# Windowed attention: the loop over chunks written out, with constant waits and addresses

## Chip, cores and metric

One core of one Trainium2 chip. The metric is the device time of one launch in microseconds; lower is better. TensorE does the matrix products, VectorE, ScalarE and GpSimd the element work, and SyncE issues DMAs. Each engine runs its own instruction stream, and the streams meet at semaphores.

## The reference, cut to what matters

```python
# x: (2, 2048, 256) float32
mod = (silu(c) @ wmod).reshape(2, 6, 1, 256)
sa, ca, ga, sb, cb, gb = ...                    # ga, gb kept at least 0.25 in size
h = layernorm(x) * (1 + ca) + sa
q, k, v = h @ Wq, h @ Wk, h @ Wv                # 16 heads of 64
scores = q @ k.T / sqrt(64), kept where i - 64 <= j <= i
x = x + ga * (softmax(scores) @ v) @ Wo         # the first attention: the stage changed
h = layernorm(x) * (1 + cb) + sb
x = x + gb * ffn(h)                             # latent attention, then 8 experts, top 2: not changed
```

## The kernel before

The first attention works in 8 chunks of 512 tokens, four to a sequence, and each chunk in 8 slots, one for each pair of heads. A slot projects k and q of its own pair and some of the values, and does scores and softmax of the pair before, transposes of the pair two before, the product with the values three before, and the output projection four before; the pipeline runs on across chunk boundaries. In a chunk's slots 1 to 7 the layernorm and transposes of the next chunk are done. Products are taken as three products of high and low halves (`hi`, `lo`). Chunks 0 and 7 are written out; chunks 1 to 6 are one hardware loop (`Fori`), in which semaphore targets and some addresses are computed from the loop counter in registers. Each `need` is a wait; `apart=True`, and every wait of SyncE, is followed by an increment of a semaphore `carrier` that nobody waits for, a separate instruction that takes up the wait. The stages behind (`latent_attention`, `experts`) start when this one has ended.

Of the kernel before, what the change touches and what calls it, by code (L numbers as in the profile page):

```python
# [24 lines left out]
NB = 2  # L25
# [3 lines left out]
CT = CH // P  # L29
NC = SEQ // CH  # L30
NG = NB * NC
# [24 lines left out]
START = 1  # L56
# [110 lines left out]
def windowed_attention(nc, sems, A, x1, mv2):  # L167

    with ExitStack() as ctx:
# [6 lines left out]
        mask = sb("mask", [P, NC, KW], BF16)  # L176
        mask0 = sb("mask0", [P, KW], BF16)
        bc = sb("bc", [P, 3, NB, D], F32)


        with ExitStack() as c2:
# [7 lines left out]
            row = lambda j, b: bc[:, j, b, :] if j < 3 else late[:, j - 3, b, :]  # L189
# [46 lines left out]
            def _(pool):  # L236
# [17 lines left out]
        xa = sb("xa", [P, CT, D], F32)  # L254
        xr = sb("xr", [P, CT, D], F32)
# [7 lines left out]
        mv_now = sb("mv_now", [P, CT, 2], F32)  # L263
# [22 lines left out]
        S = {n: sems.take("wa_" + n) for n in names}  # L286

        PER = dict(x=16, xr=16, bn=CT, ag=CT, nwt=3, var=1, sd=1, rs=1, xn=CT, hm=CT, h=CT, hT=KD, hhi=KD, hlo=KD,
                   vp=2 * CT, vhi=2 * CT, vlo=2 * CT, vhalo=32, s=2 * HP, ttr=HP * CT, exp=HP * CT, rc=HP * CT,
                   pn=HP * CT, t=HP * CT, thi=HP * CT, tlo=HP * CT, pv=2 * HP, oc=2 * HP, oa=2 * HP, ohi=HP, olo=HP, wo=HP,  # L290
                   pq=HP, pk=HP, qhi=HP, qlo=HP, khi=HP, klo=HP, krest=HP, ksave=HP,
                   mask=1, res1=CT, res2=CT, out=16, bn2=CT, ag2=CT, mvc=1)
# [5 lines left out]
        SLOTS = HP  # L298
# [9 lines left out]
        def counts(eng, g):  # L308

            def need(name, n, apart=False):  # L310
                if isinstance(g, int) and g * PER[name] + n <= 0:
                    return
                eng.wait_ge(S[name], START + g * PER[name] + n)
                if apart or eng is nc.sync:
                    eng.sem_inc(S["carrier"], 1)
            return need

        def chunks(eng, begin, slot):

            begin(counts(eng, 0), 0)  # L320
            for w in range(SLOTS):
                slot(counts(eng, 0), counts(eng, 1), 0, w, lambda i: i >= 0, True)
            with eng.Fori(1, NG - 1) as g:
                for w in range(SLOTS):
                    slot(counts(eng, g), counts(eng, g + 1), g, w, lambda i: True, True)
            for w in range(SLOTS):
                slot(counts(eng, NG - 1), None, NG - 1, w, lambda i: True, False)
            for w in range(4):
                slot(counts(eng, NG), None, NG, w, lambda i: i < 0, False)

        def of_batch(g, row):

            b = (g >> (NC.bit_length() - 1)) & (NB - 1)
            return bc[:, row, bass.ds(b, 1), :].rearrange("p o d -> p (o d)")

        BLOCKS = [(0, WIN, 0)] + [(WIN + KW * t, KW if t < CT - 1 else P, P * t) for t in range(CT)]

        @block.sync
        def _(sp):
            def load_x(nxt, m):  # L340
                nxt("hT", 0)
                sp.dma_start(xa[:], A["x"][:, bass.ds(m * CT, CT), :]).then_inc(S["x"], 16)

            def load_residual(need, g):
                need("out", 0)
                need("bn2", 0)
                sp.dma_start(xr[:], A["x"][:, bass.ds(g * CT, CT), :]).then_inc(S["xr"], 16)

            def value_halo(need, part):
                need("pv", 8 * part - 8)  # L350
                need("vhalo", 16 * part)
                sp.dma_start(v_st[WIN:P, 0, 8 * part:8 * part + 8, :].bitcast(F32),
                             v_st[WIN:P, CT, 8 * part:8 * part + 8, :].bitcast(F32)).then_inc(S["vhalo"], 16)

            def store(need, g):
                need("res2", 0)
                sp.dma_start(x1[:, bass.ds((g - 1) * CT, CT), :], xr[:]).then_inc(S["out"], 16)

            load_x(counts(sp, 0), 0)
            sp.wait_ge(S["init"], INIT)  # L360
            load_x(counts(sp, 1), 1)
            value_halo(counts(sp, 0), 0)
            value_halo(counts(sp, 0), 1)
            load_residual(counts(sp, 0), 0)
            with sp.Fori(1, NG - 1) as g:
                load_x(counts(sp, g + 1), g + 1)
                value_halo(counts(sp, g), 0)
                value_halo(counts(sp, g), 1)
                store(counts(sp, g), g)
                load_residual(counts(sp, g), g)  # L370
            value_halo(counts(sp, NG - 1), 0)
            value_halo(counts(sp, NG - 1), 1)
            store(counts(sp, NG - 1), NG - 1)
            load_residual(counts(sp, NG - 1), NG - 1)
            store(counts(sp, NG), NG)
            sp.wait_ge(S["out"], START + 16 * NG)

# [156 lines left out]
        def _(dve):  # L534
# [74 lines left out]

            def first_mask(need, g):  # L610
                need("ttr", 0)
                nc.vector.tensor_copy(mask0[:], mask[:, bass.ds(g & (NC - 1), 1), :].rearrange("p o d -> p (o d)")).then_inc(S["mask"], 1)
                need("mask", 1)

            def residual(need, g, t):
# [18 lines left out]

            def keep_variances(need, g):
                need("ag2", 0)
                nc.vector.tensor_copy(mv2[:, bass.ds((g - 1) * CT, CT), :], mv_now[:]).then_inc(S["mvc"], 1)

            def begin(need, g):
                moments(need)  # L640
# [7 lines left out]
            def slot(need, nxt, g, w, live, more):  # L648
                if live(w - 1):
                    ttr(need, w - 1, 0)  # L650
                if w == 4 and live(-1):
                    residual(need, g, 1)
                if live(w - 2):
                    t_lo(need, w - 2, 0)
                if live(w - 1):
                    ttr(need, w - 1, 1)
                if live(w - 3):
                    o_add(need, w - 3, 0)
                if live(w - 1):
                    recip(need, w - 1, 0)  # L660
                if live(w):
                    k_lo(need, w)
                if live(w - 2):
                    t_lo(need, w - 2, 1)
                if w == 4 and live(-1):
                    residual(need, g, 2)
                if live(w - 1):
                    ttr(need, w - 1, 2)
                    recip(need, w - 1, 1)
                if w == 4 and live(-1):  # L670
                    residual(need, g, 3)
                if live(w - 1):
                    ttr(need, w - 1, 3)
                if w == 0 and live(0):
                    first_mask(need, g)
                if more and w == 1:
                    moments(nxt)
                if more and w == 2:
                    variances(nxt)
                if more and w == 3:  # L680
                    inverse_roots(nxt)
                if more and w == 4:
                    normalise(nxt)
                if w == 5 and live(-1):
                    residual_moments(need, 0)
                    residual_moments(need, 1)
                if w == 6 and live(-1):
                    residual_variances(need, g)
                if w == SLOTS - 1 and live(-1):
                    keep_variances(need, g)  # L690
                if live(w - 2):
                    t_lo(need, w - 2, 2)
                if live(w):
                    q_lo(need, w)
                if more and w == SLOTS - 1:
                    h_lo(nxt, 0)
                if live(w - 2):
                    t_lo(need, w - 2, 3)
                if live(w - 3):
                    o_add(need, w - 3, 1)  # L700
                if more and w == SLOTS - 1:
                    h_lo(nxt, 1)
                if live(w - 1):
                    recip(need, w - 1, 2)
                if live(w):
                    for n in VALUES[w][:1]:
                        v_lo(need, n)
                if live(w - 1):
                    recip(need, w - 1, 3)
                if live(w):  # L710
                    for n in VALUES[w][1:]:
                        v_lo(need, n)
                if live(w - 3):
                    o_lo(need, w - 3)
                if w == 5 and live(-1):
                    residual_moments(need, 2)
                    residual_moments(need, 3)
                if w == 3 and live(-1):
                    residual(need, g, 0)
# [1372 lines left out]
```

## Time and profile before

| | |
|---|---|
| time, median of 3 runs | 2295.86 us (2287.61 to 2310.41) |
| profiled execution, its own time | 2291.21 us |
| its span | 2289.5 us |
| mean granted TensorE clock | 0.943 |
| instructions | 48706 |
| busy: PE, PEld | 2007.7 us (88%), 1746.1 us (76%) |
| busy: DVE, ACT, POOL | 1665.3 (73%), 1458.0 (64%), 870.3 us (38%) |

PE is a TensorE matmul, PEld a TensorE weight load, DVE VectorE, ACT ScalarE, POOL GpSimd, SP SyncE. Busy times leave out register, branch and semaphore instructions. The granted clock is a share of full speed. Every time of a stretch is counted from the start of the span. The first attention's chunks lie at about 60 to 925 us; the copy of the mask that opens a chunk starts at 67.7 us in chunk 0, at 164.9 in chunk 1, the first of the loop, at 694.4 in chunk 6, the last of the loop, and at 799.4 in chunk 7.

### The profile page before, as it was taken

To read this page: it belongs to the slowest core of one execution; us is meant where nothing else is said; L and a number is where in the kernel's file an instruction comes from. 1 tells how busy PE (TensorE), PEld (TensorE's weight loads), DVE (VectorE), ACT (ScalarE), POOL (GpSimd) and SP (SyncE) were. 2 spreads that over 40 slices of the span, in tenths; PEclk is the share of its full clock that TensorE was granted. 3 is DMA by queue.
4 is the path that set the end of the run, shared out by engine and by line. 5 is a ranking of instruction groups with operands and counts; after the bars stand their busy time and mean duration, and the time that the engine had idled before them with its cause. 6 is when DMAs were issued, how large, how long until landed. Compare 5 with 4: busy or idle time off the path is not lost. (4 is left out here: it accounts for less than half of the span.)

```text
span 2289.5 us, 48706 instructions
## 1 busy us (share of the span) xinstructions
PE 2007.7 (88%) x13983; PEld 1746.1 (76%) x13983; DVE 1665.3 (73%) x4189; ACT 1458.0 (64%) x3617; POOL 870.3 (38%) x1569
## 2 busy tenths in 40 slices
PE   2889898989889898479999999899999978779997
PEld 1677777777777777358888888688988867568886
DVE  3567777777677666578888887688888857634668
ACT  2567676766767666248888886588887843335452
POOL 2243434334243433004544552154545434460505
PEclk7899999999999999689999999999999985989998
DMA  3100000000010000610000000000000012143645
GB/s 124 29 15 15 25 14 24 23 20 19 19 33 6 24 15 10 240 64 1 0 0 0 0 0 0 1 1 0 0 0 0 0 49 83 56 159 112 196 130 162
DMA packets 66377, 95.42 MB, mean 42 GB/s; under 512 B 7472, under 2 KB 56496, under 8 KB 66096
## 3 DMA queue, kind: packets, MB, share of 16 engines
q1 hardware_dynamic: 60080, 76.97, 10.4%
q0 software_dynamic: 6144, 16.79, 2.2%
q8 instruction: 50, 0.82, 0.2%
q14 instruction: 103, 0.84, 0.1%
HBM read 51.00 MB, written 38.54 MB: 39 GB/s over the span
## 5 line engine op out<-in xcount | busy, mean ns | idle before, releaser
L398 POOL TENSOR_SCALAR wa_prob<-wa_prob,wa_rinv 128x192 f32<-128x192 f32 x512 | 242.5, 489 | 520.6 <-DVE wa_rinv L567 520.6
L1098 ACT CAST la_pThi<-la_b_t 128x512 fp32r<-128x512 f32 x512 | 292.9, 588 | 139.1 <-PE la_b_t L1414 131.0
L1169 DVE TENSOR_TENSOR la_pTlo<-la_b_t,la_pThi 128x512 fp32r<-128x512 f32 x520 | 346.7, 684 | 42.8 <-ACT la_pThi L1098 40.3
L1037 POOL TENSOR_SCALAR la_prob<-la_prob,la_rinv,la_level 128x1024 f32<-128x1024 f32 x256 | 305.6, 1205 | 77.6 <-DVE la_rinv L1280 77.6
L1271 DVE TENSOR_REDUCE la_nmax<-la_b_s 128x1 f32<-128x1024 f32 x256 | 311.4, 1217 | 22.8 <-PE la_b_s L1403 22.8
L1414 PE MATMUL la_b_t<-la_ident,la_prob 128*128 128x128 f32 x2048 | 302.8, 276 | 12.0 <-DVE la_pTlo L1169 5.7
L1111 ACT ACTIVATE la_prob<-la_b_s,la_nmax 128x1024 f32<-128x1024 f32 x256 | 288.4, 1127 | 7.6 <-DVE la_nmax L1271 5.7
L1414 PEld LDWEIGHTS la_b_t<-la_ident,la_prob 128*128 128x128 f32 x2048 | 234.5, 141 | 63.7 <-DVE la_pTlo L1169 36.1
L1423 PE MATMUL la_b_o<-la_pThi,la_v_st 128*128 128x256 f32 x1024 | 270.0, 297 | 0.0
L1423 PE MATMUL la_b_o<-la_pTlo,la_v_st 128*128 128x256 f32 x1024 | 254.4, 282 | 0.0
L1403 PE MATMUL la_b_s<-la_khi,la_q_now 128*128 128x512 f32 x512 | 220.4, 430 | 13.5 <-ACT la_prob L1111 13.5
L458 ACT ACTIVATE wa_prob<-wa_prob,wa_nmax 128x192 f32<-128x192 f32 x512 | 229.1, 451 | 4.6 <-DVE wa_nmax L559 4.4
L1403 PE MATMUL la_b_s<-la_klo,la_q_now 128*128 128x512 f32 x512 | 203.8, 398 | 0.0
L1423 PEld LDWEIGHTS la_b_o<-la_pThi,la_v_st 128*128 128x128 f32 x1024 | 194.2, 190 | 2.7
L1423 PEld LDWEIGHTS la_b_o<-la_pTlo,la_v_st 128*128 128x128 f32 x1024 | 194.1, 190 | 2.6
L559 DVE CUSTOM_DVE_ANT_0 wa_prob<-wa_b_s,wa_mask 128x192 f32<-128x192 f32 x512 | 160.0, 349 | 39.7 <-PE wa_b_s L778 22.9
L788 PE MATMUL wa_b_t<-wa_ident,wa_prob 128*128 128x128 f32 x512 | 134.0, 288 | 14.9 <-issue 14.8
L1031 POOL TENSOR_TENSOR la_part<-la_rsum,la_level 128x2 f32<-128x2 f32 x128 | 25.0, 195 | 304.5 <-ACT la_level L1119 304.5
L536 DVE TENSOR_TENSOR wa_pT1lo<-wa_b_t,wa_pT1hi 128x384 fp32r<-128x384 f32 x128 | 71.1, 556 | 85.1 <-ACT wa_pT1hi L465 82.8
L536 DVE TENSOR_TENSOR wa_pT0lo<-wa_b_t,wa_pT0hi 128x384 fp32r<-128x384 f32 x128 | 70.8, 553 | 81.3 <-ACT wa_pT0hi L465 79.3
L789 PE MATMUL wa_b_t<-wa_ident,wa_prob 128*128 128x128 f32 x512 | 128.5, 277 | 0.0
L778 PEld LDWEIGHTS wa_b_s<-wa_kk,wa_qq 64*128 64x128 f32 x1536 | 95.7, 188 | 36.1 <-issue 30.2
(318 smaller groups left out, 5330.2 us busy)
## 6 DMA issues: line engine op xcount, KB each, us to landing
x_sorted<-la_zeros SPq DMA_DIRECT2D x10, 1024.0 KB
ex_arena<-x_sorted SPq DMA_DIRECT2D x80, 128.0 KB, 2.4
y_sorted<-ex_arena SPq DMA_DIRECT2D x80, 128.0 KB
ex_arena<-in_experts SPq DMA_DIRECT2D x9, 768.0 KB, 4.1
wa_xa<-in_x SPq DMA_DIRECT2D x8, 512.0 KB, 5.2
wa_v_st<-wa_v_st SPq DMA_DIRECT2D x16, 256.0 KB
wa_xr<-in_x SPq DMA_DIRECT2D x8, 512.0 KB, 3.9
x_scratch<-wa_xr SPq DMA_DIRECT2D x8, 512.0 KB, 2.7
```

The lines of the kernel that those rows point to most:

```text
L398: x = nc.gpsimd.tensor_scalar(p, p, rinv[:, r, hd:hd + 1], 1.0, ALU.mult, ALU.mult)
L458: x = nc.scalar.activation(p, p, ACT.Exp, bias=nmax[:, n % RING, hd:hd + 1], scale=-1.0, accum_out=rsum[:, n % RING, hd:hd + 1])
L536: nc.vector.tensor_tensor(out, source, hi.bitcast(F32), ALU.subtract).then_inc(S[sem], 1)
L559: x = nc.vector.tensor_tensor_reduce(prob[:, n % RING, hd, WIN:], b_s[hd][:, SW * (t % 2):SW * (t % 2) + KW], m, -float(DH) ** -0.5, 3.4e3 ...
L1037: nc.gpsimd.tensor_scalar(p, p, rinv[:, h:h + 1], level[:, h, j:j + 1], ALU.mult, ALU.mult).then_inc(S["pn"], 1)
L1098: nc.scalar.copy(pT[0][:, 4 * j:4 * j + 4, h % 2, :], b_t[j % 2][:].rearrange("p (k n) -> p k n", k=4)).then_inc(S["thi"], 1)
L1111: nc.scalar.activation(prob[:, h, HALF * j:HALF * j + HALF], b_s[:, 2 * j:2 * j + 2, :].rearrange("p a n -> p (a n)"), ACT.Exp, bias=nmax[ ...
L1169: return nc.vector.tensor_tensor(out, psum, hi.bitcast(F32), ALU.subtract)
L1271: nc.vector.tensor_reduce(nmax[:, h, j:j + 1], b_s[:, 2 * j:2 * j + 2, :].rearrange("p a n -> p (a n)"), AX.X, ALU.max, negate=True).then_ ...
L1403: x = nc.tensor.matmul(b_s[:, j, :], q_now[:, h, :], kk[w][:, 512 * j:512 * j + 512], start=(w == 0), stop=(w == 1))
L1414: x = nc.tensor.transpose(b_t[j % 2][:, P * (k % 4):P * (k % 4) + P], prob[:, h, P * k:P * k + P], ident[:])
L1423: x = nc.tensor.matmul(b_o[:, 0:2 * P], v_st[:, k, :], pT[w][:, k, :, :].rearrange("p h n -> p (h n)"), start=(k == 0 and w == 0), stop=(k ...
```

## The change

The loop over the chunks is written out in Python for all 8 chunks, so that every wait's target and every address is a constant. The increments of `carrier` are gone, and so are the separate copies of first and last chunk in the source. The order of the work on each engine stays.

```diff
             def need(name, n, apart=False):
-                if isinstance(g, int) and g * PER[name] + n <= 0:
-                    return
-                eng.wait_ge(S[name], START + g * PER[name] + n)
-                if apart or eng is nc.sync:
-                    eng.sem_inc(S["carrier"], 1)
+                if g * PER[name] + n > 0:
+                    eng.wait_ge(S[name], START + g * PER[name] + n)
             return need
 
         def chunks(eng, begin, slot):
             begin(counts(eng, 0), 0)
-            for w in range(SLOTS):
-                slot(counts(eng, 0), counts(eng, 1), 0, w, lambda i: i >= 0, True)
-            with eng.Fori(1, NG - 1) as g:
+            for g in range(NG):
                 for w in range(SLOTS):
-                    slot(counts(eng, g), counts(eng, g + 1), g, w, lambda i: True, True)
-            for w in range(SLOTS):
-                slot(counts(eng, NG - 1), None, NG - 1, w, lambda i: True, False)
+                    slot(counts(eng, g), counts(eng, g + 1), g, w, lambda i: g > 0 or i >= 0, g + 1 < NG)
             for w in range(4):
                 slot(counts(eng, NG), None, NG, w, lambda i: i < 0, False)
 
         def of_batch(g, row):
-            b = (g >> (NC.bit_length() - 1)) & (NB - 1)
-            return bc[:, row, bass.ds(b, 1), :].rearrange("p o d -> p (o d)")
+            return bc[:, row, g // NC, :]
...
-                sp.dma_start(xr[:], A["x"][:, bass.ds(g * CT, CT), :]).then_inc(S["xr"], 16)
+                sp.dma_start(xr[:], A["x"][:, g * CT:(g + 1) * CT, :]).then_inc(S["xr"], 16)
...
             load_x(counts(sp, 0), 0)
             sp.wait_ge(S["init"], INIT)
-            load_x(counts(sp, 1), 1)
-            value_halo(counts(sp, 0), 0)
-            value_halo(counts(sp, 0), 1)
-            load_residual(counts(sp, 0), 0)
-            with sp.Fori(1, NG - 1) as g:
-                load_x(counts(sp, g + 1), g + 1)
+            for g in range(NG):
+                if g + 1 < NG:
+                    load_x(counts(sp, g + 1), g + 1)
                 value_halo(counts(sp, g), 0)
                 value_halo(counts(sp, g), 1)
-                store(counts(sp, g), g)
+                if g > 0:
+                    store(counts(sp, g), g)
                 load_residual(counts(sp, g), g)
...
```

The other loads and stores of SyncE, the copy of the mask and the copy of the variances get constant slices in the same way.

## Rows read from the trace of the kernel before

**Rows 1.** Busy time in stretches of chunks 2 and 3, inside the loop.

A row has the stretch, its length in us, then for each engine the busy us and the instructions (x), and last the granted clock, the DMA share and GB/s. The bounds are starts of a pair's halo copy on GpSimd.

```profile
280.39:291.66 11.27, 11.27 (x91) 9.79 (x92) 9.59 (x35) 8.63 (x28) 4.28 (x12) 1.00 0.00 1
...
348.14:359.50 11.36, 10.11 (x80) 8.32 (x79) 8.58 (x32) 8.56 (x26) 7.08 (x16) 1.00 0.01 1
...
359.50:386.22 26.72, 21.92 (x179) 18.70 (x178) 16.27 (x53) 17.32 (x51) 8.32 (x22) 1.00 0.10 31
```

**Rows 2.** The same stretches outside the loop: chunks 6 to 7, chunk 0, chunk 7.

```profile
782.86:809.17 26.31, 21.84 (x179) 18.68 (x178) 16.32 (x53) 17.25 (x51) 8.36 (x22) 1.00 0.00 1
135.10:146.36 11.26, 10.05 (x80) 8.32 (x79) 8.46 (x30) 8.55 (x26) 7.08 (x15) 1.00 0.01 1
809.17:820.43 11.26, 11.26 (x91) 9.78 (x92) 8.36 (x31) 8.57 (x28) 4.26 (x11) 1.00 0.01 2
```

**Rows 3.** Waits in one loop body, 271 to 377 us (us, times, longest).

```profile
PE wa_b_x L736 <- DVE wa_hTlo L536: 2.7, 1, 2.7
...
DVE wa_prob L559 <- issue: 1.1, 1, 1.1
```

More of the change, by code:

```diff
@@ L341, in load_x @@
                 nxt("hT", 0)
-                sp.dma_start(xa[:], A["x"][:, bass.ds(m * CT, CT), :]).then_inc(S["x"], 16)
+                sp.dma_start(xa[:], A["x"][:, m * CT:(m + 1) * CT, :]).then_inc(S["x"], 16)
             def load_residual(need, g):
@@ L356, in store @@
                 need("res2", 0)
-                sp.dma_start(x1[:, bass.ds((g - 1) * CT, CT), :], xr[:]).then_inc(S["out"], 16)
+                sp.dma_start(x1[:, (g - 1) * CT:g * CT, :], xr[:]).then_inc(S["out"], 16)
             load_x(counts(sp, 0), 0)
             sp.wait_ge(S["init"], INIT)
-            load_x(counts(sp, 1), 1)
-            value_halo(counts(sp, 0), 0)
-            value_halo(counts(sp, 0), 1)
-            load_residual(counts(sp, 0), 0)
-            with sp.Fori(1, NG - 1) as g:
-                load_x(counts(sp, g + 1), g + 1)
+            for g in range(NG):
+                if g + 1 < NG:
+                    load_x(counts(sp, g + 1), g + 1)
                 value_halo(counts(sp, g), 0)
                 value_halo(counts(sp, g), 1)
-                store(counts(sp, g), g)
+                if g > 0:
+                    store(counts(sp, g), g)
                 load_residual(counts(sp, g), g)
[L371 to L374, printed above, removed]
             store(counts(sp, NG), NG)
@@ L611, in first_mask @@
                 need("ttr", 0)
-                nc.vector.tensor_copy(mask0[:], mask[:, bass.ds(g & (NC - 1), 1), :].rearrange("p o d -> p (o d)")).then_inc(S["mask"], 1)
+                nc.vector.tensor_copy(mask0[:], mask[:, g % NC, :]).then_inc(S["mask"], 1)
                 need("mask", 1)
@@ L636, in keep_variances @@
                 need("ag2", 0)
-                nc.vector.tensor_copy(mv2[:, bass.ds((g - 1) * CT, CT), :], mv_now[:]).then_inc(S["mvc"], 1)
+                nc.vector.tensor_copy(mv2[:, (g - 1) * CT:g * CT, :], mv_now[:]).then_inc(S["mvc"], 1)
             def begin(need, g):
```

## The prediction

> Where the change acts, TensorE sets the pace. In the loop a slot from one key halo to the next (280.39 to 291.66 us) takes 11.27 us, and TensorE is busy for all 11.27 of them [rows 1]. Chunks 0 and 7 are already written out with constant waits and addresses, so they show what the change buys. The same slot in chunk 7 takes 11.26 us, again with TensorE full [rows 2]. The slot before a boundary takes 11.36 us in the loop [rows 1] and 11.26 in chunk 0 [rows 2]. VectorE works 1.2 us more in the loop's first slot (9.59 against 8.36) and that costs nothing either. So the register arithmetic ahead of each wait is hidden.
>
> What remains is the way round the loop. The two slots across a boundary take 26.72 us inside the loop [rows 1] and 26.31 us where the loop is left for chunk 7 [rows 2]: 0.41 us. VectorE shows one gap of 1.1 us there that nothing recorded explains [rows 3], probably the jump; TensorE's 2.7 us for the low half of h lies at the same place [rows 3], and I expect most of it to stay, since a dependence ends it.
>
> The sum: 0.41 us at the boundary and about 0.1 us in each of three slots with slack, or 0.7 us a chunk, over six looped chunks 4 us; the entry into the loop perhaps 2 us more. The increments of the carrier semaphore go too, in all eight chunks; chunks 0 and 7 have them, so these rows can't price them, but with TensorE full I give them 0 to 5 us and count 2. Together 8 us of 2296, 0.3%.
>
> The strongest way to the other side is code: six chunks of new instructions must be fetched where one was repeated. If every looped slot caught one stop of the size of that 1.1 us gap on the engine that counts, 48 slots would cost 53 us and the time would be 2349 us; chunks 0 and 7, written out, show no such stops in their slots [rows 2].
>
> I predict 2288 us, between 2270 and 2301. Faster by over 1%: 0.14; within 1%: 0.81; slower by over 1%: 0.05.

## The result, and the profile after

The kernel became slightly slower.

| | before | after |
|---|---|---|
| time, median of 20 runs each | 2295.45 us (2287.61 to 2310.41) | 2307.45 us (2302.95 to 2313.72) |
| ratio to before, 95% interval | | 1.0051 (1.0037 to 1.0065) |
| profiled execution, its span | 2289.5 us | 2308.6 us |
| mean granted TensorE clock | 0.943 | 0.929 |
| instructions | 48706 | 46644 |
| the last halo copy of the first attention starts at | 886.34 us | 904.56 us |

The profiled execution before is one of the shorter ones (2291.21 us) and the one after a longer one (2310.34 us), so their spans lie 19.1 us apart where the medians of 20 lie 12.0 apart. Of the 19.1 us, 18.2 are there when the last pair's halo is copied (the last row, read from the timeline of GpSimd), so the first attention holds nearly all of the loss between these two executions. From the page after, the busy times:

```profile
span 2308.6 us, 46644 instructions
...
PE 2034.1 (88%) x13983; PEld 1766.2 (77%) x13983; DVE 1662.0 (72%) x4189; ACT 1457.2 (63%) x3617; POOL 872.4 (38%) x1569
```

TensorE is busy for 26.4 us more (2034.1 against 2007.7) with the very same 13983 matmuls. VectorE, ScalarE and GpSimd stay within 3.3 us. The same matmuls took longer.

A chunk's slots are counted from 0 to 7; a slot is taken from the start of its pair's halo copy to the next.

Busy time in stretches of the kernel after: slot 1, slot 6, and twice the two slots across a chunk boundary (7 and the next chunk's 0), with the same columns as in [rows 1].

```profile
281.53:292.80 11.27, 11.27 (x93) 9.79 (x91) 9.57 (x35) 8.59 (x27) 4.30 (x12) 1.00 0.01 2
348.96:360.35 11.39, 10.48 (x84) 8.71 (x82) 8.85 (x37) 8.58 (x26) 7.10 (x16) 1.00 0.01 2
360.35:390.82 30.47, 26.00 (x179) 21.99 (x177) 16.61 (x54) 17.15 (x50) 8.45 (x21) 0.83 0.09 27
796.79:827.95 31.16, 26.70 (x179) 22.60 (x177) 16.60 (x54) 17.15 (x50) 8.45 (x22) 0.78 0.00 1
```

The full slot takes 11.27 us as before [rows 1]. The pair of slots across the boundary takes 30.47 us where it took 26.72, and 31.16 where it took 26.31 [rows 2], with the same 179 matmuls. The column before the last two tells why: the granted clock, 1.00 in both pairs before, is 0.83 and 0.78. In the slot before the boundary and the one behind it, separately:

```profile
360.35:378.36 18.01, 13.54 (x74) 11.29 (x73) 7.68 (x22) 7.43 (x21) 4.15 (x12) 0.72 0.14 45
378.36:390.82 12.46, 12.46 (x107) 10.70 (x105) 8.93 (x32) 9.73 (x29) 4.30 (x11) 1.00 0.00 1
```

The clock has two levels, 2.4 GHz and half of it, so a mean of 0.72 over 18.01 us is 10.1 us at half (0.28 x 2 x 18.01). Short stretches show where it falls and where it comes back:

```profile
367.00:367.50 0.50, 0.00 (x0) 0.00 (x0) 0.45 (x2) 0.50 (x4) 0.00 (x0) 1.00 0.95 324
367.50:368.00 0.50, 0.00 (x0) 0.00 (x0) 0.47 (x2) 0.50 (x4) 0.00 (x0) 0.81 1.11 422
368.00:368.50 0.50, 0.00 (x0) 0.00 (x0) 0.50 (x2) 0.50 (x2) 0.00 (x0) 0.50 0.67 131
...
377.50:378.00 0.50, 0.50 (x3) 0.40 (x2) 0.50 (x1) 0.00 (x0) 0.41 (x2) 0.50 0.00 0
378.00:378.50 0.50, 0.50 (x6) 0.38 (x4) 0.08 (x1) 0.13 (x1) 0.50 (x3) 0.95 0.00 0
```

In TensorE's timeline of the kernel after one sees where it sits: the last transposes of the chunk, the idle time, and the first products of the next chunk.

```profile
365.74 0.27 PE L775 MATMUL wa_b_t<-wa_ident,wa_prob 128*128 128x128 f32 x1
368.63 1.22 PE L722 MATMUL wa_b_x<-wa_hThi,wa_wqkvhi 128*128 128x512 f32 x2 [2.62 <-DVE wa_hTlo L522]
369.65 1.05 PE L722 MATMUL wa_b_x<-wa_hTlo,wa_wqkvhi 128*128 128x512 f32 x2
...
371.49 1.59 PE L764 MATMUL wa_b_s<-wa_kk,wa_qq 64*128 64x192 f32 x12
...
378.70 0.92 PE L764 MATMUL wa_b_s<-wa_kk,wa_qq 64*128 64x192 f32 x12
```

And the same place in the kernel before:

```profile
364.90 0.27 PE L789 MATMUL wa_b_t<-wa_ident,wa_prob 128*128 128x128 f32 x1
367.86 0.73 PE L736 MATMUL wa_b_x<-wa_hThi,wa_wqkvhi 128*128 128x512 f32 x2 [2.69 <-DVE wa_hTlo L536]
368.43 0.63 PE L736 MATMUL wa_b_x<-wa_hTlo,wa_wqkvhi 128*128 128x512 f32 x2
...
369.45 0.91 PE L778 MATMUL wa_b_s<-wa_kk,wa_qq 64*128 64x192 f32 x12
```

The idle time is no longer than before: 2.62 us against 2.69 [rows 3], ended by the same instruction of VectorE. But behind it two products take 1.05 us instead of 0.63, twelve score products 1.59 instead of 0.91, until about 378 us, where twelve again take 0.92. The clock has fallen to its lower level in an idle time over which it had stayed up before.

How often this happens, read from the halo copies: the length of the two slots across each of the seven boundaries, in us.

| boundary | 0/1 | 1/2 | 2/3 | 3/4 | 4/5 | 5/6 | 6/7 | sum |
|---|---|---|---|---|---|---|---|---|
| before | 28.19 | 26.74 | 26.72 | 26.71 | 26.84 | 26.77 | 26.31 | 188.3 |
| after | 28.06 | 30.54 | 30.47 | 30.44 | 29.14 | 29.63 | 31.16 | 209.4 |

The boundaries lose 21.2 us, and the other slots of the stage give 2.9 us back, which makes the 18.2. The granted clock is 0.78 to 0.88 at all seven boundaries after; before, it is 0.88 at the first and 1.00 at the other six. The boundary is not the only place where it falls: in slot 4, where TensorE waits 3.0 to 3.1 us for the residual, it falls in every one of chunks 1 to 6, before as well as after. In chunk 2 the slot takes 15.38 and 15.35 us so; in chunks 5 and 6 of the kernel after the fall is longer, and the slot takes 16.1 us.

```profile
319.33:334.71 15.38, 12.93 (x91) 11.44 (x92) 11.15 (x39) 7.99 (x24) 4.43 (x12) 0.89 0.09 35
320.44:335.79 15.35, 12.81 (x91) 11.30 (x91) 10.96 (x39) 7.97 (x24) 4.46 (x12) 0.89 0.09 36
```

Among the waits after the change (271 to 377 us) the one for h stands as before; the gap of VectorE put down to "issue" [rows 3] is gone:

```profile
PE wa_b_x L722 <- DVE wa_hTlo L522: 2.6, 1, 2.6
```

### The profile page after: what moved, and what is told of

It reads as the page before. It is cut to its first block and busy times, and to the rows that moved or that the text cites. A ratio compares the mean times of both kernels' runs of the same rounds, so it can differ in the third digit from the quotient of the medians.

```text
span 2308.6 us, 46644 instructions
## 1 busy us (share of the span) xinstructions
PE 2034.1 (88%) x13983; PEld 1766.2 (77%) x13983; DVE 1662.0 (72%) x4189; ACT 1457.2 (63%) x3617; POOL 872.4 (38%) x1569
## 5 line engine op out<-in xcount | busy, mean ns | idle before, releaser
L774 PE MATMUL wa_b_t<-wa_ident,wa_prob 128*128 128x128 f32 x512 | 136.9, 293 | 15.7 <-DVE wa_pT0lo L522 10.1
L775 PE MATMUL wa_b_t<-wa_ident,wa_prob 128*128 128x128 f32 x512 | 131.5, 282 | 0.0
```

## The experiments

Two theories stood at first. Theory C: the change itself costs nothing, but it makes a chunk a little shorter, so that the idle time at the boundary now comes at another moment for the clock, and the clock falls. Rivals M and F: the change costs something itself, by waits merged into other instructions (M) or by code that must be fetched (F), and the clock only follows. In the table, "long" boundaries are those of seven whose two slots take over 28 us in the profiled execution. The kernel after has seven.

Every ratio is to the kernel before on the same chip; the kernel after was timed only at first (2307.45 us against 2295.45). The last two rows are from the second chip.

| kernel | time, us | ratio to before (95%) | long |
|---|---|---|---|
| before | 2294.56 and 2293.93 (two chips) | | 1 (in the profiled execution shown above) |
| after, carriers put back | 2306.15 | 1.0045 (1.0030 to 1.0060) | 5 |
| after, idle time filled | 2288.92 | 0.9965 (0.9945 to 0.9985) | 0 |
| before, idle time filled | 2294.15 | 0.9993 (0.9973 to 1.0013) | 1 |
| after, two products added a chunk | 2308.13 | 1.0046 (1.0026 to 1.0067) | 5 |
| after, three products added | 2304.32 | 1.0049 (1.0031 to 1.0067) | 4 |
| after, four products added | 2296.96 | 1.0016 (0.9998 to 1.0033) | 2 |

### Carriers put back

```diff
-                if g * PER[name] + n > 0:
-                    eng.wait_ge(S[name], START + g * PER[name] + n)
+                if g * PER[name] + n <= 0:
+                    return
+                eng.wait_ge(S[name], START + g * PER[name] + n)
+                if apart or eng is nc.sync:
+                    eng.sem_inc(S["carrier"], 1)
```

> The kernel after the change with the increments of the carrier semaphore put back: the loop stays written out, all targets and addresses stay constants. Theory C (the clock): the change itself costs nothing; it shifts TensorE's work a little against the clock, so that the 2.6 us of idle before the first product of a chunk, which the kernel before also has (2.7 us), now brings the clock down to half for 10.2 us at each chunk's start. By it this kernel takes one of two times: about 2295 us with chunks of 105.8 us if the carriers' timing is what held the clock, about 2307 us with chunks of 109.2 us if the loop's was. Rival M (merged waits: without a carrier a wait sits on the compute instruction or in an instruction of 51 ns ahead of it, and releases later): 2295 us, with the first slots of a chunk back at 26.7 us. Rival F (the written-out code has to be fetched): 2307 us or a little more.

Measured: 2306.15 us. With the carriers back and the loop still written out the loss stays, so the carriers are not what it hangs on. Rival M, which said 2295 us, falls. The trace holds a comparison inside one kernel: boundaries 1/2, 2/3 and 3/4 of it, the same code three times.

```profile
257.65:283.98 26.33, 21.86 (x179) 18.69 (x178) 16.52 (x53) 17.27 (x51) 8.30 (x21) 1.00 0.10 31
363.08:392.34 29.26, 24.79 (x179) 21.11 (x178) 16.33 (x53) 17.25 (x51) 8.36 (x21) 0.88 0.09 28
472.08:502.70 30.62, 26.15 (x179) 22.10 (x178) 16.51 (x53) 17.26 (x51) 8.35 (x21) 0.83 0.09 26
```

With the clock at 1.00 a written-out boundary takes 26.33 us, 0.4 less than in the loop. The length goes with the clock alone: VectorE's, ScalarE's and GpSimd's work is the same within 0.2 us. The waits at the first and the third of these places show the same two idle times of TensorE. This is the first of them, a boundary whose clock stayed up, where L725 is the product:

```profile
PE wa_b_x L725 <- DVE wa_hTlo L525: 2.6, 1, 2.6
PE wa_b_x L754 <- DVE wa_qq L525: 1.9, 1, 1.9
```

So neither the length of the idle time, to the tenth of a microsecond, nor what ends it decides whether the clock falls.

### The idle time filled, after and before

```diff
                 if live(w - 2):
                     transposes(need, w - 2, 3)
+                if more and w == SLOTS - 1:
+                    nxt("hlo", 1)
+                    for _ in range(9):
+                        nc.tensor.matmul(x_bank("klo", 0)[:], wqkv[0][:, 0, 0:P], wqkv[0][:, 0, 0:512], start=True, stop=True)
```

> The kernel after the change, with nine products of 128x512 that nobody reads put into TensorE's idle 2.6 us before the first product of chunks 1 to 7 (they begin once the last low half of h of the next chunk but one is done, and take about 0.24 us each at the full clock). They are added work; the wait that ends the idle time stays. Theory C: the clock no longer falls at the chunk's start; the last slot and the first together take 26.3 to 26.7 us instead of 30.5, seven times 4 us less, so 2275 to 2285 us. Rival M and rival F (late release of waits, fetching of code): the time stays at 2307 us or grows by what the nine products delay, up to 2 us a chunk, 2307 to 2320 us.

> The control: the kernel before the change with the same nine unread products in the same place. Its clock does not fall at the start of a chunk, so theory C has nothing to win there: 2290 to 2300 us, against a gain of over 20 us in the kernel after the change. If both kernels gain alike, the filling helps by something else than the fall that the change brought.

Measured: 2288.92 us for the kernel after so filled, 2294.15 us for the kernel before. Nine products more in each of seven chunks take 18.5 us off the kernel after and nothing off the kernel before, as far as the scatter lets one tell (2294.15 against 2294.56). Boundaries 2/3, 3/4 and 5/6 of the filled kernel after:

```profile
356.70:383.93 27.23, 25.38 (x188) 21.58 (x186) 16.49 (x54) 17.14 (x50) 8.44 (x21) 0.94 0.10 30
462.79:489.00 26.21, 23.82 (x188) 20.15 (x186) 16.50 (x54) 17.16 (x50) 8.43 (x21) 1.00 0.11 31
674.52:700.75 26.23, 23.83 (x188) 20.19 (x186) 16.41 (x54) 17.15 (x50) 8.44 (x22) 1.00 0.10 31
```

Four of seven boundaries run at the full clock, three still have a short fall that costs 1 us each. In the kernel before so filled, the first three boundaries have such a short fall too (27.11, 28.36 and 27.74 us), so the filling shortens the falls and does not rule them out. The fall is the cause of the loss, not something that comes with it: with it shortened or gone, written-out code with all its waits in place runs without the loss. The time missed the expected 2275 to 2285 us by 4 us. The expectation reckoned with seven times 4 us, but the boundaries gave 23.0 us (209.4 to 186.4), since three of the seven had taken only 28.06, 29.14 and 29.63 us and three kept a short fall, and slots 4, which the filling does not touch, lost 2.3 us by longer falls (they took 15.3 to 16.5 us in this kernel). The two filled kernels also bear on what the change is worth by itself: 2288.92 against 2294.15. With ten runs each, scattered over 10 and 15 us, the 5 us between them are a likely gain and not one that is clear of noise.

### Work added to every chunk: two, three, four products

```diff
             def slot(need, nxt, g, w, live, more):
+                if w == 1 and live(w):
+                    bank_free(need, "klo", w)
+                    for _ in range(2):          # 3 and 4 in the other two kernels
+                        nc.tensor.matmul(x_bank("klo", w)[:], wqkv[0][:, 0, 0:P], wqkv[0][:, 0, 0:512], start=True, stop=True)
                 if live(w):
                     pk(need, w)
```

> The kernel after the change with two unread products of 128x512 added in slot 1 of every chunk, where TensorE is full: 0.47 us more of work a chunk, ahead of the same waits, and no wait changed. Rivals M and F: 8 times 0.47 is 4 us more, 2311 us. Theory C: the chunk is as long again as before the change where no clock falls, so the idle time at the chunk's start can meet the clock as in the kernel before; if it does, chunks go back to 105.8 us and the time to about 2295 us although work was added. If it does not, 2311 us, and the dose was not the right one.

Measured with two: 2308.13 us, five long boundaries. Not the right dose, and by itself it tells nothing against the rivals, which said 2311. Its trace gave the length of a chunk whose boundary is not long: 105.4 us from slot 1 of chunk 1 to slot 1 of chunk 2, where a looped chunk of the kernel before takes 105.8. A new rival stood beside theory C for the next two: L, that the loop itself helps.

> As the kernel with two added products a chunk, with three: 0.71 us of unread work in slot 1 of every chunk, no wait changed. Theory C, the clock's fall at a chunk's start hit or missed by the time at which the idle comes: without such a fall a chunk took 105.4 us with the carriers kept and 105.5 us with two products, and both fell at most starts; the kernel before has chunks of 105.81 us and no such fall in the loop. Three products give 105.7 us, within 0.1 us of that, so most or all of the looped starts should be free of the fall: chunks of 105.8 us and about 2296 us, 10 us less than with two products. Rival L, what helps the kernel before is the loop itself (its jump, or code that need not be fetched anew), not the length of the chunk: 2307 plus 8 times 0.71, 2309 to 2313 us, with falls at most starts.

> The same with four added products, 0.95 us a chunk, which gives chunks of 105.95 us where no clock falls at the start, 0.14 us longer than those of the kernel before. Theory C: if the chunks can adjust by that much (a slot shortens where the slow clock meets idle time), again chunks of 105.8 us and about 2296 us; if not, falls at some of the starts and 2300 to 2308 us. Rival L: 2307 plus 8 times 0.95, 2311 to 2315 us.

Measured: 2304.32 us with three, 2296.96 us with four. So 0.95 us of work that nobody reads in each chunk makes the kernel 10.5 us faster than it is without; against the kernel before on each chip it is 3.0 us slower where it was 12.0 slower, or 9 us less. Boundary 1/2 and three later ones of the kernel with four:

```profile
253.26:284.56 31.30, 26.84 (x182) 22.71 (x180) 16.67 (x54) 17.13 (x50) 8.42 (x21) 0.84 0.09 26
363.24:390.29 27.05, 22.58 (x182) 19.32 (x180) 16.60 (x54) 17.14 (x50) 8.43 (x21) 1.00 0.10 30
469.00:496.05 27.05, 22.59 (x182) 19.32 (x180) 16.59 (x54) 17.14 (x50) 8.43 (x22) 1.00 0.10 30
680.56:707.61 27.05, 22.59 (x182) 19.32 (x180) 16.49 (x54) 17.13 (x50) 8.43 (x21) 1.00 0.10 30
```

After two long boundaries the chunks settle at 105.73 to 105.80 us, the length of the looped chunks before (105.80 to 105.92), and no boundary is long any more. With three they settle at 105.6 to 105.7 us from chunk 3 on, and only the last boundary is long again. The seven boundaries together take 209.4 us without added work and 205.5, 201.8 and 196.5 us with two, three and four products. The expectation for three (2296 us) missed by 8 us, with the falls at four of seven boundaries that rival L had named, 5 us below that rival's time; it settled nothing. For four the first of theory C's two outcomes came (2296 us), and rival L's 2311 to 2315 us did not. Rivals L and F fall with that: this code is written out and has no loop, and its time is within 0.3% of that of the kernel before.

## Why the prediction was wrong

Forecast were 2288 us, 8 us less, with 2270 to 2301 us as the range. The chip took 2307.45 us, 12.0 us more than before (2295.45).

**The main cause.** At each chunk's start TensorE waits 2.6 us for VectorE to finish the low half of the next chunk's h. In the kernel before its clock stayed at 2.4 GHz over that wait at six of seven boundaries. With the loop written out it fell to 1.2 GHz at all seven, for 7 to 14 us each in the stretches read (mean clock 0.88 over 28.06 us at the first, 0.78 over 31.16 us at the last), though the wait is no longer than before (2.62 us against 2.69). The two slots across a boundary then take 28.1 to 31.2 us instead of 26.3 to 28.2, together 21.2 us more in the profiled executions, whose spans differ by 19.1 us where the medians differ by 12.0. That the fall is the cause was shown by filling the idle 2.6 us with nine products that nobody reads: the kernel after went from 2307.45 to 2288.92 us, the kernel before, so filled too, took 2294.15 us against 2294.56 without.

**Step by step.**

- *TensorE sets the pace, and the register arithmetic ahead of the waits is hidden.* Right: the slot in which TensorE is always busy takes 11.27 us before and after. One reading offered for it was wrong: that VectorE works 1.2 us more in that slot inside the loop (9.59 us) than in the last chunk (8.36) has nothing to do with the loop, since the last chunk has no next chunk to prepare (35 instructions against 31). Written out, the slot keeps its 9.57 us.
- *0.4 us less at a boundary, and 0.1 us in each of three slots with slack, 4 us in all.* The 0.4 is right as long as the clock stays up: a written-out boundary at the full clock took 26.33 us with the carriers put back, against 26.72 in the loop. The 0.1 was not found in the slot it was read from: a chunk's seventh slot takes 11.33 to 11.36 us in the loop and 11.38 to 11.41 written out. With the idle time filled in both kernels the written-out one was 5 us faster (2288.92 against 2294.15), which fits the forecast gain but is not clear of the scatter.
- *The carriers, the increments of a semaphore that nobody waits for, are worth 0 to 5 us.* Put back alone they moved the time from 2307.45 to 2306.15 us, nothing that can be told apart. In the traces a chunk's sixth slot shows them, 13.4 us with them and 13.2 without, and so does the first chunk, where the fourth slot takes 11.96 us with them (clock 0.86) and 10.44 without (1.00): there the change spares a fall of the clock. In the time of the whole kernel this may be covered by the falls at the boundaries, of which the traced execution with the carriers had five long ones, and not seven.
- *The entry into the loop costs about 2 us, which the change saves.* Wrong, and the trace of the kernel before had the sign. The two slots between chunks 0 and 1 took 28.19 us before, and take 28.06 after, without any loop to enter. The rows, before and after, have the same reason in the clock column:

```profile
146.36:174.55 28.19, 23.64 (x179) 19.83 (x178) 16.55 (x53) 17.31 (x51) 8.32 (x21) 0.88 0.10 29
144.10:172.16 28.06, 23.59 (x179) 19.78 (x177) 16.42 (x53) 17.16 (x50) 8.45 (x22) 0.88 0.10 29
```

- *The 2.7 us of idle time at the boundary stays, since a dependence ends it.* It stayed, but this is the step that failed: its price was taken to be its own length. The price of an idle time of TensorE is its length and what the clock does in it, and the prediction took the clock of 1.00 in its rows as given. The term for the clock stood at nothing, and 21.2 us were lost there. The first boundary of the kernel before had already shown that the same wait can bring the clock down (0.88), at a cost of about 1.5 us (28.19 against 26.72); after the change it costs 4.1 us at the third boundary (30.47 against 26.33) and 4.9 at the last (31.16 against 26.31).
- *The way to the other side is the fetching of code, 2349 us.* The sign was right, the mechanism was not. The two queues that the profile calls instruction moved 95 packets over the first attention instead of 93 (1.18 MB instead of 0.90), and with four products added per chunk the same written-out code took 2296.96 us, as much as the loop within the interval (1.0016, 0.9998 to 1.0033).

**Why the clock fell after and not before.** The runs show that the length of the wait does not decide, and they point to the length of a chunk. A looped chunk took 105.8 us, one after the other, with no long boundary among them. Written out and with the clock up at the boundary, a chunk is shorter: 105.4 us with the carriers put back, by the 0.4 us saved at the boundary. In that kernel each boundary that stayed short was followed by one that was caught, and five of seven were. With unread work added, 0.95 us a chunk, chunks are 105.8 us again, and the last five boundaries were short; with 0.71 us they are 105.6 to 105.7 us, and three in a row were short, with 0.47 us they are 105.4 to 105.5 us, and no two in a row were short. That a shorter chunk brings the idle time a little earlier each time in step with whatever the clock goes by is the explanation that fits; no run shows that step itself. The page "TensorE: Matmul & The Clock Gate" of the Trainium skill, section "Part 1: The HAM clock gate", says of the window in which TensorE's activity is watched that it is "free-running — it doesn't reset when your kernel starts". The runs agree with that: the same code with the same wait had its mean clock at 1.00, 0.88 and 0.83 over three boundaries of one execution. The section "HAM oscillation — how this bites in real kernels" of that page reckons the loss as half of the time at the lower clock. That would be 5.1 us for the 10.1 us here, an estimate; the measured 4.1 us is less. The clock falls about 0.8 us before the wait is over (at 367.8 us, the first product starts at 368.63), and the products behind do not take twice as long: 1.59 us against 0.91 for twelve.

What stays open: at which moment an idle time must come for the clock to fall, and why the chunks keep to 105.8 us so well that no boundary inside the loop was caught in the execution traced. Each kernel was traced in one execution. Of 31 further executions of the kernel before, six took 2300.07 to 2306.07 us at a mean clock of 0.934 to 0.939, where the others had 0.938 to 0.944; whether they had falls at boundaries too is not shown. The added products lengthen a chunk and also give TensorE more work; a delay without work was not tried, nor a kernel with the loop kept and only the carriers taken out.

## What to carry to other kernels

Where TensorE sets the pace, look for its idle times of a few microseconds that come again in every tile (here 2.6 us, with 1.9 us shortly before), and read the granted clock of the stretch behind each, at every repeat and not at one: a wait that is harmless at six places and costs 1.5 us at the seventh is one that a small change can turn into 4 us at most of them, as this one did. A change that saves half a microsecond in such a period is not priced by rows at the full clock alone; fill the idle time with products that nobody reads, or remove the wait, and only then judge the change. Compare variants with that filling in both: without it the change read 12 us slower here, with it 5 us faster, which is within the scatter.

## What the runs showed of the hardware that was not expected

- The same idle time of TensorE (2.6 us, with another of 1.9 us some 2 us ahead of it) left its clock at 2.4 GHz at one boundary and brought it down to 1.2 GHz at the next, in the same execution of the written-out kernel with the carriers put back: 26.33, 29.26 and 30.62 us for the same 179 matmuls at three boundaries in a row.
- Added work made the written-out kernel faster: 0.95 us more a chunk, 9 to 10.5 us less in all; 63 unread products of 128x512 in idle time, 18.5 us less.
- Chunks of a periodic kernel can settle at one length, in one traced execution each: 109.2 to 109.4 us for four of six chunks after the change, 105.7 to 105.8 us with four products added, 105.8 to 105.9 us in the loop before.
- The register arithmetic for the waits cost nothing where TensorE was full: 11.27 us a slot with it and without.
